# Node layers: the projection as quarter products between the layers' steps, and the neighbour bias added by VectorE in the neighbour sums

**Profiler page.** How to read it: one execution, slowest core, us unless ns; L and a number is a source line. 1 busy time by engine, 2 the same in 40 slices (tenths; PEclk the granted TensorE clock), 3 DMA queues, 4 the chain that set the end, 5 groups by cost and what they waited for, 6 DMA issues and landing times. The chain is left out here.

```text
span 6185.3 us, 102994 instructions
## 1 busy us (share of the span) xinstructions
PE 4919.0 (80%) x24220; PEld 3291.6 (53%) x24230; DVE 3805.5 (62%) x6854; ACT 2624.1 (42%) x6588; POOL 3335.4 (54%) x3747
## 2 busy tenths in 40 slices
PE   0889999979999999999993766667777776339980
PEld 0444455568888888888882433322222225326650
DVE  8986566658888888888884655544444444512224
ACT  1678777756666666666661222200000001002220
POOL 1677777767777767676760010177777771230006
PEclk7899999989999999999996888899999996569995
DMA  6556677767777777777774323077677774143337
GB/s 260 212 203 232 249 275 276 274 218 253 254 253 251 254 252 254 254 254 251 253 220 161 134 91 127 30 207 208 208 208 208 208 200 90 63 180 115 115 113 230
DMA packets 402498, 1252.36 MB, mean 202 GB/s; under 512 B 64460, under 2 KB 77984, under 8 KB 401568
## 3 DMA queue, kind: packets, MB, share of 16 engines
q0 software_dynamic: 219200, 721.66, 35.7%
q1 hardware_dynamic: 119904, 296.02, 13.2%
q10 hardware_dynamic: 63360, 234.32, 11.8%
HBM read 843.99 MB, written 407.76 MB: 202 GB/s over the span
## 5 line engine op out<-in xcount | busy, mean ns | idle before, releaser
L824 POOL DMA_INDIRECT p_got<-table_a,p_words x880 | 907.2, 1031 | 578.0 <-DMA p_words<-rows 247.4
L1457 PE MATMUL p_ps_a<-p_got,p_hot 128*128 128x512 f32 x1760 | 825.1, 613 | 319.2 <-DMA p_got<-table_b,p_index 204.9
L361 POOL DMA_INDIRECT rows<-p_stage,p_index x784 | 814.1, 1038 | 407.7 <-issue 346.2
L1429 POOL DMA_INDIRECT p_got<-table_b,p_index x880 | 841.4, 956 | 309.6 <-issue 231.0
L852 PEld LDWEIGHTS p_ps_a<-p_hot,p_m 128*128 128x128 f32 x5280 | 728.5, 192 | 233.4 <-issue 0.9
L887 ACT ACTIVATE p_hot<-p_hot,p_words 128x128 f32<-128x128 f32 x2640 | 820.3, 389 | 14.4
L385 PE MATMUL p_ps_w<-p_wf,p_h 128*128 128x512 f32 x1568 | 822.8, 606 | 0.0
L937 DVE SCALAR_TENSOR_TENSOR p_sums<-p_sums,edge_keep,p_ps_a 128x1024 f32 x441 | 564.7, 1281 | 350.3 <-PE p_ps_a L855 350.3
L1457 PEld LDWEIGHTS p_ps_a<-p_got,p_hot 128*128 128x128 f32 x1760 | 321.3, 192 | 818.4 <-issue 743.4
L855 PE MATMUL p_ps_a<-p_hot,p_m 128*128 128x128 f32 x5280 | 734.0, 275 | 0.0
L852 PE MATMUL p_ps_a<-p_hot,p_m 128*128 128x128 f32 x5280 | 731.8, 275 | 0.0
(11 more groups left out here) (298 smaller groups left out, 7603.8 us busy)
## 6 DMA issues: line engine op xcount, KB each, us to landing
p_words<-rows ACTq DMA_DIRECT2D x440, 520.0 KB, 3.7
rows<-p_zeros SPq DMA_DIRECT2D x98, 520.0 KB, 2.6
packed<-p_zeros SPq DMA_DIRECT2D x53, 512.0 KB, 7.6
p5b_rows<-packed SPq DMA_DIRECT2D x106, 256.0 KB, 2.6
results<-p5b_y SPq DMA_DIRECT2D x106, 256.0 KB, 2.1
agg<-p_sums SPq DMA_DIRECT2D x49, 512.0 KB
p_agg<-agg SPq DMA_DIRECT2D x49, 512.0 KB, 5.2
p_got<-table_a,p_words POOLq DMA_INDIRECT x880, 4.3
```

What stands on the lines that cost most here:

```text
L361: nc.gpsimd.indirect_dma_start(out=io["rows"], out_offset=bass.IndirectOffsetOnAxis(ap=index[:, k, c:c + 1], axis=0), in_=stage[:, k, c, : ...
L824: nc.gpsimd.indirect_dma_start(out=got[:, u, c, :], out_offset=None, in_=io["table_a"], in_offset=bass.IndirectOffsetOnAxis(ap=words[:, u, ...
L1429: nc.gpsimd.indirect_dma_start(out=got[:, k, c, :], out_offset=None, in_=io["table_b"], in_offset=bass.IndirectOffsetOnAxis(ap=index[:, k, ...
L1457: nc.tensor.matmul(ps_a[:, g, :], hot[:, u % 2, c, :], got[:, u, c, :], start=(c % 2 == 0), stop=(c % 2 == 1)).then_inc(spent, 1)
```

**Old kernel.**

| what | us |
|---|---|
| time, median of 3 runs | 6187.33 |
| time of the profiled execution | 6187.14 |
| its span in the profile | 6185.3 |
| PE busy in the span | 4919.0 (80%) |
| DVE busy in the span | 3805.5 (62%) |
| ACT busy in the span | 2624.1 (42%) |
| POOL busy in the span | 3335.4 (54%) |
| within the node layers, from 3500 to 3600 us: PE, DVE, ACT, POOL busy | 70.06, 58.06, 29.16, 9.67 |
| the same 100 us: mean granted clock of TensorE | 0.84 |
| within the neighbour sums, from 4100 to 4200 us: PE, DVE, ACT, POOL busy | 75.42, 51.45, 3.72, 75.64 |
| the same 100 us: mean granted clock of TensorE | 0.98 |

**Computes.**

```python
S = shifted_softplus(agg_s @ W1_s) @ W2_s          # agg: edge sums, 8 parts of 128 used here as 2 + 6
V = (agg_v @ W1_v) @ W2_v
x = x + concat(S, V)
h = clip(round(relu(bitlinear(layernorm(x), w_up))))
x = x + bitlinear(h, w_down)                       # bitlinear: ternary weights, 8-bit rows
support = layernorm(x) @ weight                    # 512 x 512, float32: "the projection"
x = x + segment_sum(support[src] * edge_vals[:, None], dst) + bias
```

**Change tried.** The projection is cut into 36 steps a batch (seven turns, 28 quarter products of 128x512, and a last empty one). One step stands behind each tile of the second layer (7), 19 stand in the stretch of the first norm, ten stand among the up products; none are left among the down products. The projection has PSUM banks of its own (`ps_t`, `ps_o`), and four row buffers. The first layer of batch i + 1 is done among the down products of batch i, tile by tile, and its softplus at the end of batch i. The sums of the first batch are loaded ahead of `x`. GpSimd adds no bias any more; in the neighbour sums VectorE adds it, one tile of `acc` in each of the first 49 turns of the loop, four steps each.

```diff
+        RR = 4
...
-        ps_b = m.psum("ps_b", [P, 2, 1024], BF16)
-        ps_3 = m.psum("ps_3", [P, 2, 512])
+        ps_b = m.psum("ps_b", [P, 2, 512], BF16)
+        ps_t = m.psum("ps_t", [P, 512])
+        ps_o = m.psum("ps_o", [P, 2, 512])
...
+        STEPS = 5 * TB + 1
+        IN_BACK, IN_LAYERS = TB, TB + 3
+        IN_NORM = STEPS - IN_BACK - IN_LAYERS
+        def step_of(n):
+            if n == 0:
+                return 0, "turn"
+            j, part = (n - 1) // 5, (n - 1) % 5
+            return (j + 1, "turn") if part == 2 else (j, part - (part > 2))
...
-            sp.dma_start(bias[:], io["gnn_bias"].to_broadcast([P, D])).then_inc(w_in, 16)
-            sp.dma_start(acc[:], io["x"][0:NPAD, :].rearrange("(t p) d -> p t d", p=P)).then_inc(x_in, 16)
...
             for j in range(TB):
                 load_sums(j, j)
+            sp.dma_start(acc[:], io["x"][0:NPAD, :].rearrange("(t p) d -> p t d", p=P)).then_inc(x_in, 16)
...
+            def project(i, n):
+                j, part = step_of(n)
+                if j == TB:
+                    return
+                t = i * TB + j
+                if part == "turn":
+                    pe.wait_ge(xn_ok, t + 1)
+                    pe.wait_ge(xT_ok, ONE + t)
                     for k in range(4):
...
+                        mm = nc.tensor.transpose(ps_t[:, k * P:(k + 1) * P], xp[:, j, k * P:(k + 1) * P], ident)
                     mm.then_inc(xturn_ok, 1)
...
+                    return
+                if part == 0:
+                    pe.wait_ge(xT_ok, ONE + t + 1)
+                    pe.wait_ge(row_ok, ONE + t + (-1 if j else 0))
+                mm = nc.tensor.matmul(ps_o[:, j % 2, :], xT[:, j % 2, part, :], wg[:, part, :], start=part == 0, stop=part == 3,
+                                      skip_group_check=True)
+                if part == 3:
                     mm.then_inc(prod_ok, 1)
...
+            def batch(i, first, last):
+                pe.wait_ge(sT_ok, ONE + i + 1)
+                pe.wait_ge(x2_ok, ONE + i * TB)
                 for j in range(TB):
...
+                    back(i, j)
+                    if not first:
+                        project(i - 1, j)
+                if not first:
+                    for n in range(IN_BACK, IN_BACK + IN_NORM):
+                        project(i - 1, n)
+                pe.wait_ge(vT_ok, ONE + (i + 1) * TB)
                 for j in range(TB):
...
+                    turn_codes(i, j, 4, q_ok)
+                    if not first:
+                        project(i - 1, IN_BACK + IN_NORM + (j if j >= 3 else 2 * j) + (3 if j >= 3 else 0))
+                    up(i, j)
+                    if not first and j < 3:
+                        project(i - 1, IN_BACK + IN_NORM + 2 * j + 1)
+                pe.wait_ge(relu_ok, ONE + (i + 1) * TB)
+                pe.wait_ge(x1_ok, ONE + (i + 1) * TB)
                 for j in range(TB):
...
+                    turn_codes(i, j, 2, q2_ok)
+                    if not last:
+                        first_layer(i + 1, j)
+                    down(i, j)
+            for j in range(TB):
+                first_layer(0, j)
+            batch(0, True, False)
+            with pe.Fori(1, NBATCH - 1) as i:
+                batch(i, False, False)
+            batch(NBATCH - 1, False, True)
+            for n in range(STEPS):
+                project(NBATCH - 1, n)
...
+            def project(i, n):
+                j, part = step_of(n)
+                if j == TB or part in (0, 1, 2):
+                    return
+                t = i * TB + j
+                if part == "turn":
+                    act.wait_ge(xturn_ok, t + 1)
+                    act.wait_ge(prod_ok, ONE + t + (-1 if j else 0))
+                    nc.scalar.copy(xT[:, j % 2], ps_t[:].rearrange("p (k n) -> p k n", k=4)).then_inc(xT_ok, 1)
+                else:
+                    act.wait_ge(prod_ok, ONE + t + 1)
+                    act.wait_ge(row_out[j % RR], ONE_DMA + 16 * stored(i, j))
+                    nc.scalar.copy(row[:, j % RR, :], ps_o[:, j % 2, :]).then_inc(row_ok, 1)
+            def take_first(i, j):
+                act.wait_ge(first_ok, ONE + i * TB + j + 1)
+                nc.scalar.copy(sT[:, j], ps_1[:, j % 2, :].rearrange("p (k n) -> p k n", k=4)).then_inc(vT_ok, 1)
+            def softplus(i):
                 act.wait_ge(sT_ok, ONE + i)
...
+                act.wait_ge(vT_ok, ONE + (i + 1) * TB)
                 link(nc.scalar.activation(soft[:], sT[:, :, 0, :], ACT.Abs))
                 link(nc.scalar.activation(soft[:], soft[:], ACT.Exp, scale=-1.0))
                 nc.scalar.activation(soft[:], soft[:], ACT.Ln, bias=half[:], scale=0.5).then_inc(soft_ok, 1)
+            def batch(i, first, last):
+                t = i * TB
+                if not first:
+                    for n in range(IN_BACK):
+                        project(i - 1, n)
                 norms.root(act, 2 * i + 1)
                 if not first:
...
+                    for n in range(IN_BACK, IN_BACK + IN_NORM):
+                        project(i - 1, n)
                 for j in range(TB):
                     b = j % 2
                     act.wait_ge(qturn_ok, 2 * t + j + 1)
                     act.wait_ge(up_ok, ONE + t + (j - 1 if j else 0))
                     nc.scalar.copy(qT[:, b], ps_b[:, b, 0:D].rearrange("p (k n) -> p k n", k=4)).then_inc(qT_ok, 1)
+                    if not first:
+                        project(i - 1, IN_BACK + IN_NORM + (j if j >= 3 else 2 * j) + (3 if j >= 3 else 0))
                     act.wait_ge(up_ok, ONE + t + j + 1)
...
+                    nc.scalar.activation(hid[:, j, :], ps_1[:, b, 0:FF], ACT.Relu, scale=scal[:, 2, j:j + 1]).then_inc(relu_ok, 1)
+                    if not first and j < 3:
+                        project(i - 1, IN_BACK + IN_NORM + 2 * j + 1)
                 for j in range(TB):
                     b = j % 2
                     act.wait_ge(qturn_ok, 2 * t + TB + j + 1)
                     act.wait_ge(down_ok, ONE + t + (j - 1 if j else 0))
                     nc.scalar.copy(qT[:, b, 0:2], ps_b[:, b, 0:FF].rearrange("p (k n) -> p k n", k=2)).then_inc(qT_ok, 1)
+                    if not last:
+                        take_first(i + 1, j)
                 norms.root(act, 2 * i + 2)
...
+                if not last:
+                    softplus(i + 1)
+            for j in range(TB):
+                take_first(0, j)
+            softplus(0)
+            batch(0, True, False)
+            with act.Fori(1, NBATCH - 1) as i:
                 link.enter(i - 1, 2)
...
+                batch(i, False, False)
+                link.leave(NBATCH - 2)
+            batch(NBATCH - 1, False, True)
+            for n in range(STEPS):
+                project(NBATCH - 1, n)
...
-        @block.gpsimd
-        def _(pool):
-            pool.wait_ge(w_in, 16 * 8)
-            with pool.Fori(0, NB) as t:
-                pool.wait_ge(xn_ok, t + 1)
-                nc.gpsimd.tensor_tensor(acc[:, ds(t, 1), :], acc[:, ds(t, 1), :], bias[:].unsqueeze(1), ALU.add)\
-                  .then_inc(biased, 1)
...
+        bias = m.sb("bias", [P, D])
...
+            sp.dma_start(bias[:], io["gnn_bias"].to_broadcast([P, D])).then_inc(kept_in, 16)
...
-            with dve.Fori(0, STEPS - 1) as i:
+            def add_bias(t, entry):
+                a = acc[:, ds(t, 1), :].rearrange("p o d -> p (o d)")
+                dve.wait_ge(added, ONE + entry)
+                nc.vector.tensor_tensor(a, a, bias[:], ALU.add).then_inc(biased, 1)
+                dve.wait_ge(biased, t + 1)
+            with dve.Fori(0, NB) as i:
+                add_bias(i, 2 * QB * i)
+                for u in range(QB):
+                    step(QB * i + u, u, True)
```

More of the change, by code:

```diff
@@ L1012, in node_layers @@
         wg = m.sb("wg", [P, 4, D])
-        bias = m.sb("bias", [P, D])
         ident_b = m.sb("ident_b", [P, P], BF16)
@@ L1030, in node_layers @@
         xT = m.sb("xT", [P, 2, 4, P])
-        row = m.sb("row", [P, 2, D])
+        row = m.sb("row", [P, RR, D])
         scal = m.sb("scal", [P, 8, TB])
@@ L1061, in node_layers @@
         up_ok = m.primed("up_ok")
-        relu_ok = m.sem("relu_ok")
+        relu_ok = m.primed("relu_ok")
         q2_ok = m.sem("q2_ok")
@@ L1067, in node_layers, with stored @@
         xturn_ok = m.sem("xturn_ok")
-        xT_ok = m.sem("xT_ok")
+        xT_ok = m.primed("xT_ok")
         prod_ok = m.primed("prod_ok")
         row_ok = m.primed("row_ok")
-        row_out = [m.primed_dma(f"row_out{k}") for k in range(2)]
-        biased = m.sem("biased")
+        row_out = [m.primed_dma(f"row_out{k}") for k in range(RR)]
         start_word = m.sb("start_word", [P, 2 * len(m.dma_sems)])
         block = ctx.enter_context(nc.Block())
-        EVEN, ODD = (TB + 1) // 2, TB // 2
-        def uses(i, j):
-            return (EVEN if j % 2 == 0 else ODD) * i + j // 2 + 1
+        STEPS = 5 * TB + 1
+        IN_BACK, IN_LAYERS = TB, TB + 3
```

(143 more changed lines are left out.)

**Forecast.** The prediction took VectorE's chain to bound the node layers and GpSimd the neighbour sums; 108 us from six batches, 8 at the start and 3 at the end, less 5 for the bias, gave 6187 - 119 + 5 = 6073 us, range 6040 to 6115.

**Outcome.** The kernel now needs 2.2% less time.

Four runs of the changed kernel gave 6043.78 to 6048.17 us, median 6045.4 us, beside 6186.22 us for the kernel before (four runs). The ratio is 0.9775, with a 95% interval of 0.976 to 0.9789: 141 us less. The profiled execution took 6043.78 us, with a span of 6042.0 us.

What follows compares the result with a forecast made beforehand.

Steps and rivals of the forecast that it cites:

- the sum: Whole kernel: 6187 - 119 + 5 = 6073 us, node layers' gain less the bias's cost.
- 8.4 us for the softplus: Node layers, each batch: VectorE's 8.36 us wait for the softplus goes nearly all away.
- 8.9 and 12.9 us behind the two blocks of projections: Node layers, each batch: VectorE's waits of 8.87 and 12.86 us behind the projection blocks go nearly all away.
- 4 us of the normalised tiles: Node layers: seven normalised tiles take an estimated 4 us instead of 8.03 once GpSimd adds no bias beside them.
- 34 us a batch: Node layers: VectorE's waits plus the normalised tiles' stretch, nearly all taken away before 16 us are given back.
- What is given back: Node layers, each batch: second layer 3, norm 3, up products 7, down products 3 us; 16 us in all.
- 19 steps in the norm overrun it by about 3 us, ten among the up products add about 7 us: Node layers, each batch: projection quarters on TensorE give back about 3 us in the norm, 7 among up products.
- six batches: Node layers: six batches hold a projection, each gaining 18 us (period 81 us), 108 us together.
- the first softplus under the load of `x`: Start of the node layers: the first softplus now comes under the load of x, gaining 8 us.
- the last projections: End of the node layers: the last projections overlap better, gaining 3 us.
- 49 adds of 0.69 us hide: Neighbour sums, bound by GpSimd: 34 us of VectorE's bias adds should hide; 5 us counted with the bias's load.
- its slower case: Whole kernel: 34 us a batch given back in full, bias adds slow gathers by 34 us: 6221 us; slower, chance 0.02.

**Why the prediction was right, and where its steps missed.**

The measured 6045 us is faster, as forecast, and lies near the low end of 6040 to 6115; the gain was 141 us where the sum had 114.

**The main cause.** In the node layers VectorE is the chain, and it stopped waiting for work of TensorE that it doesn't need: a full batch went from 98.9 to 78.6 us. Undoing single parts of the placement in the changed kernel prices them. With the first layer and softplus put back to the head of their own batch it took 6089.7 us (44 us more than the changed kernel's 6045.4). With the projection in two blocks it took 6078.7 us (33 us more), and with each tile's transposes besides directly ahead of its own products 6121.2 us (another 42.5 us). The start of the node layers, where the first sums are loaded ahead of `x`, is 9.3 us shorter in the traces; no run undid that alone. These come to 129 us beside a gain of 141, but they are no shares of it: each is a price with all other parts in place. The bias shows how far that goes: moved alone in the kernel before it gave nothing that can be told from zero (ratio 0.9994, interval 0.9984 to 1.0004), while adds by GpSimd (of zeros, at the same place) put back beside the changed kernel cost 45 us, and with them the prices would exceed the gain.

**Which waits go.** The prediction said that 8.4 us for the softplus, 8.9 and 12.9 us behind the two blocks of projections, and 4 us of the normalised tiles go away, 34 us a batch. The right waits were named. The wait for the softplus and the stretched tiles together gave 12.1 us a batch (12.4 forecast), and the waits behind the blocks are 21.7 us, less what is given back.

**What is given back.** The prediction had 16 us: 3 in the second layer, 3 in the norm, 7 among the up products, 3 among the down products. Two batches side by side (from 3401.85 us before and from 3541.40 us after) gave back 0.7, 0 and 5.3, and 6.8 us, 13 in all. The means over the five full batches are 1.3, 0 and 6.0, and 6.3 us, 13.6 in all; in the second layer the batches differ by the granted clock (0.86 to 0.96), and the changed kernel's batch in this pair has the highest. The total came near the forecast by luck, since one term was too large and another too small. The step that failed is "19 steps in the norm overrun it by about 3 us, ten among the up products add about 7 us". TensorE was ready with the steps of the norm when the first codes came. Of the 5.3 us 3 were no work of TensorE: ScalarE waited for a row buffer whose store stood behind ten clears in SyncE's order. With the stores issued first, and nothing else changed, the kernel took 6025.5 us, 20 us less, and from the first codes to the first ones of the down product it took 17.9 us, instead of 21.2. Before it was 24.6 us with the wait of 8.8, 15.8 without: the quarters themselves cost some 2 us where 10 were forecast. The down products were the opposite case: they gave back twice the forecast, because the first layer's products stand between the turned codes and the down product. For most tiles these take 0.67 and 1.46 us, but for the first one, behind 3.3 us in which TensorE was idle, 1.20 and 2.77 us, and VectorE waits 4.4 us for that tile.

**Seven batches.** The prediction counted six batches, those that hold a projection. Batch 0 holds none, but it too had the softplus wait and GpSimd's adds, and gave 7.8 us. This was overlooked.

**The start and the end.** For the first softplus under the load of `x` and for the last projections 8 and 3 us were forecast, and the traces have 9.3 and 4.4 us.

**The neighbour sums.** The prediction said that 49 adds of 0.69 us hide, and counted 5 us for them; the bound of 34 us was in its slower case. From the first gather to the end it is 2159.2 us before and 2159.0 us after, but they did not hide in full. From the first gather to the start of the last sum it is 1135.9 us before and 1131.6 us after, and the later stages, which the change doesn't touch, took 4 us longer in this trace. Within the 1131.6 us the gathers were faster than before, with a median of 946 instead of 954 ns, which is 7 us for 880 of them. In the one kernel that has the adds and gathers as slow as before (953 ns, with GpSimd's loop of adds of zeros in the node layers) the same stretch took 1139.8 us, 3.9 us more with the 49 adds. That figure is rough, since the stretch differs by 3 us between the six kernels that share its code and have no such loop (1131.6 to 1134.7 us). So the term of 5 us was about right, and the faster gathers, which nobody had forecast, paid for it. The rows of the gathers (shortest, median and longest in ns) are these, of the kernel before, the changed one, and the one with the adds of zeros:

```profile
L1429 POOL DMA_INDIRECT p_got<-table_b,p_index x880: 948/954/1082, 4026.1 to 5139.4; - x176
```

```profile
L1472 POOL DMA_INDIRECT p_got<-table_b,p_index x880: 940/946/1445, 3883.0 to 4992.2; - x176
```

```profile
L1481 POOL DMA_INDIRECT p_got<-table_b,p_index x880: 949/953/1472, 3921.5 to 5039.0; - x176
```

A few gathers are much longer than any before, and each of them runs beside an add of the bias that had started just ahead of it, as here in the changed kernel:

```profile
4250.34 0.69 DVE L1538 TENSOR_TENSOR all_acc<-all_acc,p_bias 128x512 f32 x1
4250.41 1.44 POOL L1472 DMA_INDIRECT p_got<-table_b,p_index  x1 [0.30 <-PE p_ps_a L1500]
```

There are four such gathers in the changed kernel (1.40 to 1.45 us) and nine beside the adds of zeros (1.10 to 1.47 us). The Trainium skill, "SBUF — State Buffer", section "Who interferes with whom", says that a VectorE op with two SBUF inputs contends with GpSimd's reads, and infers that descriptor generation, which needs the write side, isn't held up by it. The median gather agrees with that (954 ns without such adds, 953 ns with them), the longest ones do not: these gathers are up to 0.5 us longer than the median, only beside such adds, and the measurement decides. Why only these were held up stays open.

**The reason given for the bias.** The prediction booked 4 us a batch for taking GpSimd's adds away from the normalised tiles. The stretch is real, 3.3 against 8.0 us in every trace that has one or the other, but it was no gain while the wait for the softplus stood behind it. The kernel before with the bias moved alone shows it: the tiles were 4.7 us shorter and the wait behind them 5.1 us longer. On the stretch, the same page of the Trainium skill says that a VectorE copy or scalar op in its two-port mode, and a two-input op against a GpSimd op that reads SBUF, take turns with GpSimd on a shared port pair and block it or are blocked. The traces agree on VectorE's side: single normalising instructions of 544 ns stand at 1,485 ns beside the adds, and the two-input softplus step went from 1.09 to 2.15 us.

**In sum.** Of the 29 us by which the traces' 143 us exceed the forecast 114, batches 1 to 5 gave 12, batch 0 gave 8, the neighbour sums 5, start and end 3, and batch 6 took back 1.5; some 3 us are earlier stages, which the change doesn't touch. The 5 us of the neighbour sums are the adds' cost paid for by the faster gathers, and so are not to the forecast's credit.

**What to carry to other kernels.**

Find the engine whose chain sets the period, list each wait by what it waits for, and put foreign work of another engine where its partner is waiting anyway: in pieces of under a microsecond, and with the next tile's transposes in the middle of this tile's products, so that no copy is waited for. A part's worth depends on the parts that are there already: shortening what ends in a wait only lengthens the wait, so moving the bias paid only once the wait for the softplus behind it was gone. After such a move, look at the order of issues on the DMA queue: a store behind ten clears held a buffer, and through it the chain, for 4 us a batch.

**What was not expected of the hardware.**

**Issue order on SyncE.** The clears of 512 KB differ in what it takes to issue them (shortest, median, longest in ns, in the changed kernel):

```profile
L1124 SPq DMA_DIRECT2D packed<-p_zeros x53: 423/1166/1788, 3397.1 to 3745.8; - x53
```
In one batch of the changed kernel with ten of them, the first two took 0.42 us each and those from the fourth on about 1.2 us each. A store of a projected row took 0.32 us to issue by itself and 1.2 us right behind the clears. From issue to landing the stores took 5.9 us (median over the middle of the node layers) behind the clears and 2.0 us with the stores issued first. So a store behind the clears was late twice, by its issue and by its landing, and the order was worth 20 us (6045.4 against 6025.5 us); no run separates the two. The Trainium skill, "DMA: Bandwidth & Descriptors", section "Issuing engines are not separate DMA queues", calls the time that issuing takes on the sequencer usually small beside the DMA itself. For one clear the trace agrees, with 1.2 us to issue it and 7.7 us until it has landed.

**What the quarters cost in the second layer hangs on the granted clock.** These are the windows from the first residual add to the norm (start:end, length, busy time of each engine, granted clock, DMA share, GB/s). The first is of the kernel with GpSimd's adds of zeros, and reaches 0.3 us past the start of the norm; the second is of the changed kernel, the third of the kernel with the stores issued first:

```profile
3475.16:3489.00 13.84, 13.84 (x73) 10.26 (x72) 11.03 (x26) 3.04 (x4) 0.00 (x0) 0.86 0.77 229
```

```profile
3465.86:3478.33 12.47, 12.47 (x73) 9.56 (x72) 10.75 (x22) 3.04 (x4) 0.00 (x0) 0.94 0.78 242
```

```profile
3457.06:3470.67 13.61, 13.61 (x73) 10.16 (x72) 10.74 (x22) 3.04 (x4) 0.00 (x0) 0.86 0.69 232
```
The same 73 matmul records take 13.5 to 13.6 us at a granted clock of 0.86 and 12.5 us at 0.94: more of the stretch runs at the lower of the two levels, 1.2 GHz instead of 2.4 GHz. In the kernel before, with no quarters there, the stretch took 11.7 us at 0.79 and 11.5 us at 0.95, so that the lower clock cost next to nothing. What decides the clock is not shown. It was not the idle time just ahead: TensorE idled 14.39 us ahead of the first window, and 9.75 and 9.70 us ahead of the other two, which differ all the same. In the changed kernel itself one full batch has 13.6 us at 0.86 and the other four have 12.2 to 12.6 us at 0.93 to 0.96, behind idle times of 9.6 to 9.8 us.

**The gathers are faster in the kernels without an add loop on GpSimd.** The median gather of the neighbour sums is 954 ns in the kernel before and 953 ns with the adds of zeros, the two with an add loop on GpSimd in the node layers. It is 946 ns in five of the kernels without it and 949 ns in the sixth. The loop is over when the gathers run, so its adds do not run beside them. With 880 gathers 7 to 8 ns are 6 to 7 us. No run was made to test it, and why it is so stays open.
